# Mamba-2 mixer with gated feed-forward: cumulated decay rows come to all partitions by DMA instead of by pattern matmuls

## The edit

The row cum is stored in scratch as it is, not as two parts. For each pair and each half of the tokens one DMA brings the rows of two heads, broadcast to 128 partitions, into a new SBUF buffer `cb` (512 KB written each time, 16 in a group). ScalarE reads `cb` where it read the PSUM bank. The 256 `spread_` matmuls go, and so do the split of cum in the prologue and the pattern. In SyncE's queue the row loads stand alternately with the weight loads; a row load waits until the decays of the pair before have read that half.

```diff
@@ SyncE, prologue: what is stored
-            sp.wait_ge(s_da, 4)
-            sp.dma_start(d["hl"][0], chi[:, :].bitcast(F32)).then_inc(stored, 16)
-            sp.wait_ge(s_dv, 14)
-            sp.dma_start(d["hl"][1], clo[:, :].bitcast(F32)).then_inc(stored, 16)
+            sp.wait_ge(s_dv, 13)
+            sp.dma_start(d["cum"], cum[:, :]).then_inc(stored, 16)
@@ ScalarE and VectorE, prologue: the split of cum into two fp32r parts
-            act.copy(chi[:, :], cum[:, :]).then_inc(s_da, 1)
...
-            dve.wait_ge(s_da, 4)
-            link(dve.tensor_tensor(clo[:, :], cum[:, :], chi[:, :], ALU.subtract))
-            link(dve.tensor_tensor(cum[:, :], chi[:, :], clo[:, :], ALU.add))
@@ mixer: buffers
-        cg = sb("cg", [P, L], F32R)
+        cb = sb("cb", [P, 2, L])
@@ SyncE
+            def load_cum(g, p, h):
+
+                need(sp, decay, g, 4 * p - 2 + 2 * h)
+                sp.dma_start(cb[:, :, sl(h)], d["cum"][bass.ds(g * GH + 2 * p, 2), sl(h)].unsqueeze(0)
+                             .broadcast_to([P, 2, HALF])).then_inc(cum_in[h][0], 16)
...
-                for s in range(2):
-                    sp.dma_start(cg[s * GH:(s + 1) * GH, :].bitcast(F32), d["hl"][s, bass.ds(g * GH, GH), :])\
-                        .then_inc(sc_in[0], 16)
+                for h in range(2):
+                    load_cum(g, 0, h)
...
-                for n in range(6, NT + AHEAD):
-                    load_w(g, n)
+                load_w(g, 6)
+                load_w(g, 7)
+                for p in range(1, NP):
+                    load_cum(g, p, 0)
+                    load_w(g, 6 + 2 * p)
+                    load_cum(g, p, 1)
+                    if 7 + 2 * p < NT + AHEAD:
+                        load_w(g, 7 + 2 * p)
@@ TensorE (spread_ and its four calls for a pair go)
             def variance(g, back):
                 need(pe, sq_added, g, 2 * NP, back)
-                need(pe, e_done, g, 4 * NP, back)
+                need(pe, var_out, g, 0, back)
...
-            def spread_(g, p, h, a):
-
-                need(pe, e_done, g, 4 * p + 2 * h + a - 1)
-                if (p, h, a) == (0, 0, 0):
-                    need(pe, var_out, g, 0)
-                    need(pe, sc_in, g, 64)
-                did(pe.matmul(bank(spread_bank(a)), one_head[:, 2 * p + a:2 * p + a + 1].broadcast_to([P, P]),
-                              cg[:, sl(h)], start=True, stop=True), spread)
...
                     turn_x(g, p, 0)
-                    spread_(g, p, 1, 0)
                     project(g, 4 + 2 * p, 0)
-                    spread_(g, p, 1, 1)
                     turn_x(g, p, 1)
@@ ScalarE
             def decays(g, p, h, a):
-                need(act, spread, g, 4 * p + 2 * h + a + 1)
+                need(act, cum_in[h], g, 16 * (p + 1))
+                if p == 0:
+                    need(act, out_made, g, 0)
                 need(act, y_intra, g, 2 * p + h - 1)
 
-                cum = bank(spread_bank(a))
                 for c in range(CH):
-                    i = act.activation(lm[:, 2 * h + a, chunk(c)], cum[:, chunk(c)], ACT.Relu,
-                                       bias=sT[:, 0, h * CH + c, 2 * p + a:2 * p + a + 1], scale=-1.0)
+                    cc = h * CH + c
+                    i = act.activation(lm[:, 2 * h + a, chunk(c)], cb[:, a, chunk(cc)], ACT.Relu,
+                                       bias=sT[:, 0, cc, 2 * p + a:2 * p + a + 1], scale=-1.0)
                 did(i, lag)
 
                 need(act, inter_scaled, g, 2 * p + h - 1)
                 rows = slice(a * HP, (a + 1) * HP)
-                did(act.activation(e2[rows, h, :], cum[rows, :], ACT.Exp), e_done)
+                did(act.activation(e2[rows, h, :], cb[rows, a, sl(h)], ACT.Exp), e_done)
```

More of the change, by code:

```diff
@@ L69, in prologue @@
         v, u, w1, lnw, d1, e0, rr = (sb(n, [P, L]) for n in ("dv", "du", "dw", "dln", "dd", "de", "dr"))
-        dt, cum = sb("dt", [P, L]), sb("cum", [P, L])
+        dt = sb("dt", [P, L])
         place = [c["late"]]
@@ L80, in late @@
             return t
-        chi, clo = late("chi", [P, L], F32R), late("clo", [P, L], F32R)
+        cum = late("cum", [P, L])
         cdec = late("cdecp", [P, NC])
@@ L93, in prologue @@
         sm, rs = sb("sm", [P, NC]), sb("rsm", [P, NC])
-        pick = sb("pick", [P, GH])
         s_x = [sem(f"x_loaded{m}") for m in range(NC)]
@@ L154, in _ @@
                 sp.dma_start(w[0][:, n % 2, :], d["wt"][n]).then_inc(s_aw[n % 2], 16)
-            sp.wait_ge(s_da, 4)
-            sp.dma_start(d["hl"][0], chi[:, :].bitcast(F32)).then_inc(stored, 16)
-            sp.wait_ge(s_dv, 14)
-            sp.dma_start(d["hl"][1], clo[:, :].bitcast(F32)).then_inc(stored, 16)
-            sp.wait_ge(s_da, 6)
+            sp.wait_ge(s_dv, 13)
+            sp.dma_start(d["cum"], cum[:, :]).then_inc(stored, 16)
+            sp.wait_ge(s_da, 5)
             sp.dma_start(d["cdec"].rearrange("c h -> h c"), cdec[:, :], allow_slow_non_contiguous=True).then_inc(stored, 16)
@@ L195, in _ @@
             pool.memset(c["ones"][:, :], 1.0).then_inc(s_const, 1)
-            pool.tensor_tensor(pick[:, :], ident[:, 0:GH], ident[:, GH:2 * GH], ALU.add).then_inc(s_const, 1)
-            pool.wait_ge(s_const, 16)
+            pool.wait_ge(s_const, 15)
             pool.affine_select(out=c["tri"][:, :], in_=c["tri"][:, :], compare_op=ALU.is_ge, fill=0.0, base=0,
                                pattern=[[1, P]], channel_multiplier=-1).then_inc(s_const, 1)
-            pool.tensor_copy(c["one_head"][:, :], pick[:, :]).then_inc(s_const, 1)
         @block.tensor
@@ L266, in T_ @@
                 if f == 0:
-                    pe.wait_ge(s_dv, 16)
-                    pe.wait_ge(s_da, 5)
+                    pe.wait_ge(s_dv, 14)
+                    pe.wait_ge(s_da, 4)
                     pe.wait_ge(s_hw, 2)
@@ L331, in _ @@
             act.wait_ge(s_dv, 13)
-            act.copy(chi[:, :], cum[:, :]).then_inc(s_da, 1)
-            act.wait_ge(s_dv, 16)
+            act.wait_ge(s_dv, 14)
             act.activation(d1[:, :], d1[:, :], ACT.Exp).then_inc(s_da, 1)
@@ L482, in mixer @@
         (gT, gT_r), (ow, ow_r) = c["gT"], c["ow"]
-        ident, tri, ones, mhalf, one_head = (c[n] for n in ("ident", "tri", "ones", "mhalf", "one_head"))
+        ident, tri, ones, mhalf = (c[n] for n in ("ident", "tri", "ones", "mhalf"))
         cpar_b, cpar = c["cpar_b"], c["cpar"]
@@ L518, in mixer @@
         w_hi, w_lo = sem("w_hi", NT, AHEAD), sem("w_lo", NT, AHEAD)
-        sc_in, dn_in, ow_in = sem("sc_in", 64), sem("dn_in", 16), sem("ow_in", 16)
+        sc_in, dn_in, ow_in = sem("sc_in", 32), sem("dn_in", 16), sem("ow_in", 16)
+        cum_in = [sem(f"cum_in{h}", 16 * NP) for h in range(2)]
         ow_scaled = sem("ow_scaled", NP)
@@ L528, in mixer @@
         chunk_states, state_step = sem("chunk_states", 2 * NP), sem("state_step", 13 * NP)
-        spread, lag = sem("spread", 4 * NP), sem("lag", 4 * NP)
-        decay, e_done = sem("decay", 4 * NP), sem("e_done", 4 * NP)
+        lag, decay, e_done = sem("lag", 4 * NP), sem("decay", 4 * NP), sem("e_done", 4 * NP)
         m_done, m_done_pool = sem("m_done", 3 * NP), sem("m_done_pool", NP)
@@ L592, in g_low @@
             return gT_r[:, p, chunk(m)]
-        def spread_bank(a):
-            return 4 + a
         block = ctx.enter_context(nc.Block())
@@ L614, in group @@
                 if first:
-                    sp.wait_ge(const[0], 3)
-                    sp.wait_ge(stored, 16 * (4 + NC))
+                    sp.wait_ge(const[0], 2)
+                    sp.wait_ge(stored, 16 * (3 + NC))
                 need(sp, y_done, g, 0)
@@ L658, in _ @@
             pool.memset(raw[:, 0:K - 1], 0.0).then_inc(const[0], 1)
-            pool.memset(cg[:, :].bitcast(F32), 0.0).then_inc(const[0], 1)
             pool.memset(oacc[:, :, :], 0.0).then_inc(const[0], 1)
@@ L719, in group @@
                 low(g, 5)
-                need(pool, sc_in, g, 64)
+                need(pool, sc_in, g, 32)
                 for p in range(NP):
@@ L887, in group @@
                         output(g, m, 1)
-                spread_(g, 0, 0, 0)
-                spread_(g, 0, 0, 1)
                 project(g, 3, 0)
@@ L898, in group @@
                     if p:
-                        spread_(g, p, 0, 0)
-                        spread_(g, p, 0, 1)
                         intra(g, p - 1, 1)
@@ L1045, in group @@
                     tanh_gate(g, 0, 1)
-                need(act, sc_in, g, 64)
+                need(act, sc_in, g, 32)
                 decays(g, 0, 0, 0)
@@ L1242, in group @@
                 silu_gate(g, 0, 1)
-                need(dve, sc_in, g, 64)
+                need(dve, sc_in, g, 32)
                 need(dve, dn_in, g, 16)
@@ L1269, in _ @@
             group(0, True)
-            dve.wait_ge(const[0], 3)
+            dve.wait_ge(const[0], 2)
             with dve.Fori(1, G) as g:
@@ L1290, in build @@
 def build(nc, d):
```

(5 more changed lines are left out.)

## The computation

```python
xn = layernorm(x)                                   # x: 1 x 1024 x 512
proj = xn @ in_proj_w.T                             # gate, xBC, dt; H = 128 heads of 64, G = 8 groups, N = 128
xBC = silu(conv1d(xBC, 4 taps) + conv_b)            # depthwise, along the tokens
dt = softplus(dt + dt_bias)
cum = cumsum(dt * A)                                # within a chunk, per head
Ldec = tril(exp(cum[i] - cum[j]))                   # per head
y_intra = ((C_i . B_j) * Ldec * dt_j) @ x
y_inter = (C_i * exp(cum_i)) @ state carried from the chunk before
y = y_intra + y_inter + D * x
s = rmsnorm_per_group(y * silu(gate)) * norm_w @ out_w.T
return x + s * silu(ffn(xn))                        # ffn: base linear plus 8 low-rank experts, top 2
```

## The kernel as it stood

| | |
|---|---|
| median of 3 runs (lowest, highest) | 1865.74 us (1864.17, 1869.4) |
| the profiled execution, its time and its span | 1870.84 us, 1869.1 us |
| PE, weight loads | busy 1765.4 us (94%), 1449.8 us (78%) |
| DVE | 1492.8 us (80%) |
| ACT | 1211.4 us (65%) |
| POOL | 1070.4 us (57%) |
| granted TensorE clock, mean | 0.988 |
| DMA | 76.28 MB, mean 41 GB/s, 12.4% of 16 engines' span |

### Profiler output for the unedited kernel

How to read it: one execution, slowest core, us unless ns; L and a number is a source line. 1 busy time by engine, 2 the same in 40 slices (tenths; PEclk the granted TensorE clock), 3 DMA queues, 4 the chain that set the end, 5 groups by cost and what they waited for, 6 DMA issues and landing times.

```text
span 1869.1 us, 33087 instructions
## 1 busy us (share of the span) xinstructions
PE 1765.4 (94%) x10240; PEld 1449.8 (78%) x10240; DVE 1492.8 (80%) x2309; ACT 1211.4 (65%) x2607; POOL 1070.4 (57%) x657
## 2 busy tenths in 40 slices
PE   6789999999999999999999999999999998999988
PEld 6578777877788777887788777787778877788767
DVE  7678986789849987589876998588984988758984
ACT  3268773788637785488836776378764787458771
POOL 3237872477616774177733877157851677427873
PEclk9999999999999999999999999999999999999999
DMA  3321100200110000101002001010101001011003
GB/s 108 123 73 29 28 25 10 74 29 29 29 56 30 30 24 22 68 24 29 25 15 74 29 24 28 30 56 29 30 22 63 29 24 30 16 69 29 28 20 123
DMA packets 45083, 76.28 MB, mean 41 GB/s; under 512 B 16736, under 2 KB 18784, under 8 KB 43744
## 3 DMA queue, kind: packets, MB, share of 16 engines
q1 hardware_dynamic: 44896, 73.97, 12.4%
HBM read 67.14 MB, written 6.82 MB: 40 GB/s over the span
## 4 chain that ended last, share of the span: by engine, by line
PE 38%; issue 21%; POOL 19%; DVE 11%; ACT 6%; POOLq 0%; DMA 0%; DVEq 0%; ACTq 0%; SPq 0%
PE ps L796 15%; PE ps L768 15%; DVE acc L1101 7%; POOL wl L664 5%; POOL sqa L694 4%; POOL xdl L670 4%; POOL lm L678 3%; PE ps L844 2%; ACT lm L962 2%; POOL gT L685 2%; PE ps L831 1%; ACT zb L954 1%; DVE prev L1159 1%; PE ps L822 1%; DVE gT_r L1194 1%
## 5 line engine op out<-in xcount | busy, mean ns | idle before, releaser
L768 PE MATMUL ps<-xnT_hi,wh 128*128 128x512 f32 x1152 | 477.6, 415 | 26.4 <-issue 14.3
L768 PE MATMUL ps<-xnT_hi,wl 128*128 128x512 f32 x1152 | 454.6, 395 | 0.0
L768 PE MATMUL ps<-xnT_lo,wh 128*128 128x512 f32 x1152 | 453.7, 394 | 0.0
L1101 DVE SCALAR_TENSOR_TENSOR acc<-raw,cpar,acc 128x1024 f32<-128x1024 f32 x216 | 384.5, 1780 | 51.5 <-ACT acc L944 46.4
L962 ACT ACTIVATE lm<-ps,sTg 128x128 f32<-128x128 f32 x1024 | 290.9, 374 | 111.9 <-PE ps L831 110.5
L685 POOL TENSOR_TENSOR gT<-y,zb 128x512 f32<-128x512 f32 x128 | 242.7, 1896 | 178.9 <-DVE y L1182 178.9
L664 POOL TENSOR_TENSOR wl<-wraw,wh 128x512 fp32r<-128x512 f32 x144 | 251.5, 1746 | 154.5 <-ACT wh L935 154.5
L949 ACT ACTIVATE th<-acc 128x1024 f32<-128x1024 f32 x80 | 84.8, 1060 | 320.6 <-DVE acc L1101 320.6
L670 POOL TENSOR_TENSOR xdl<-xdt,sTg 128x512 f32<-128x512 f32 x128 | 137.2, 1072 | 257.9 <-DVE xdt L1140 257.9
L768 PEld LDWEIGHTS ps<-xnT_hi,wh 128*128 128x128 f32 x1152 | 218.9, 190 | 82.9 <-issue 30.2
L768 PEld LDWEIGHTS ps<-xnT_hi,wl 128*128 128x128 f32 x1152 | 218.7, 190 | 50.4
(11 more groups left out here) (219 smaller groups left out, 3325.2 us busy)
## 6 DMA issues: line engine op xcount, KB each, us to landing
wraw<-wt_in SPq DMA_DIRECT2D x147, 256.0 KB, 2.6
ow<-owt_in SPq DMA_DIRECT2D x8, 2048.0 KB, 7.4
xin<-x_in SPq DMA_DIRECT2D x8, 256.0 KB, 5.1
ffn_factor<-ff SPq DMA_DIRECT2D x8, 256.0 KB, 4.6
xc<-ffn_factor SPq DMA_DIRECT2D x8, 256.0 KB, 2.9
xc<-x_in SPq DMA_DIRECT2D x8, 256.0 KB, 3.0
out<-th SPq DMA_DIRECT2D x8, 256.0 KB, 2.0
token_scalars<-sT SPq DMA_DIRECT2D x1, 1536.0 KB, 5.7
```

The costliest lines, as they stand in the source:

```text
L768: mm = pe.matmul(bank(h), wt[:, n % 3, k * P:(k + 1) * P], xt[:, k, sl(h)], start=i == 0, stop=i == 3 * KT - 1)
L1101: did(dve.scalar_tensor_tensor(acc[:, :], raw[:, K - 1 - k:K - 1 - k + L], par[:, K - 1 - k:K - k], acc[:, :], ALU.mult, ALU.add), conv)
```

## Forecast, written ahead of the run

It took a ScalarE and convolution ring, not busy TensorE, to bound most pairs. 8 x (5.2 - 1.3) = 31 us lost, less perhaps 2 in the prologue, 24 kept: 1890 us, range 1846 to 1912.

## On the chip

Change in run time: +0.84%.

| | before | after |
|---|---|---|
| median (lowest, highest), 4 runs each | 1867.57 us (1864.17, 1869.5) | 1882.91 us (1881.91, 1883.94) |
| ratio, 95% interval | | 1.0084 [1.0065, 1.0103] |
| profiled execution, its span | 1870.84, 1869.1 us | 1883.64, 1881.9 us |
| granted TensorE clock, mean | 0.988 | 0.983 |

The kernel became 0.84% slower, about 15 us. From the page of the changed kernel: busy times, the groups that matter (busy, mean ns | idle before, releaser), and the row loads (count, KB, us to landing).

What follows compares the result with a forecast made beforehand.

Steps and rivals of the forecast that it cites:

- the ring: Loop over pairs: tanh, gates, cast, four decays, take on ScalarE, then the convolution releasing the next tanh; 19.68 us per round.
- 0.18 us of slack: Between take's end at 1045.10 and the convolution's start at 1045.28; a faster TensorE could win no more in a pair.
- The 59 us of matmuls: On TensorE: the 256 removed matmuls cost about 59 us in all, each second one starting 0.23 us after the first.
- the 65 us of waiting for exp: On TensorE: up to 65 us of waiting for ScalarE's exp goes with the 256 removed matmuls.
- A read from SBUF costs 0.04 to 0.055 us more: ScalarE's 20 decay reads per pair, moved from PSUM to SBUF, lengthen a pair by 0.8 to 1.1 us, about 0.75 after slack.
- Seven pairs in a group, 5.2 us: Seven pairs of each group bound by ScalarE and the convolution lose about 0.75 us each, 5.2 us a group.
- The group's start and pair 0 give back 1.3 us: These parts are bound by TensorE and win about 1.3 us a group, five or six matmuls' starts.
- the prologue 2: The prologue, without its split of cum, saves perhaps 2 us.
- The 5 us taken off for pairs that may hide some: Only 24 us of the summed loss was kept, since pairs near a group's ends may hide some.
- Row loads are not waited for: The row loads have most of a pair's time to land and should cost no waiting.
- The strongest other side: Short 128-column reads cost the same from SBUF; pairs win 0.18 us, group starts 1.3, prologue 2: about 1844 us; faster by over 0.3%: 0.22.

## Afterwards

### Why the prediction was right

**The main cause.** ScalarE reads the decay rows from SBUF instead of PSUM, 20 reads in a pair of heads, on the ring of instructions that closes every pair; the kernel took 1882.9 us, where 1890 had been predicted, instead of 1867.6. With the reads put back to PSUM alone, and all else of the change kept, the kernel took 1855.7 us instead of 1882.9, and a pair 19.62 us instead of 20.12.

- *TensorE, 94% busy, is not what the pair waits for: the ring is tanh, gates, cast, four decays, `take`, convolution, with 0.18 us of slack.* Right, but the slack was smaller. 256 matmuls put back into the changed kernel left the pair at 20.13 us and the whole at 1884.5. The 59 us of matmuls and the 65 us of waiting for exp were worth 0.07 us in a pair (19.68 to 19.62 with TensorE relieved and reads from PSUM), and 0.7 us at the start of a group. The 0.18 us was the distance from the end of ScalarE's `acc` to the start of the convolution; 0.10 us of it stays even where VectorE has long been idle (in the changed kernel `acc` ended at 1072.28 and the convolution started at 1072.38), so 0.08 were left to win.
- *A read from SBUF costs 0.04 to 0.055 us more, 0.8 to 1.1 us in a pair, 0.75 after the slack.* Right, at the low end; the sum went by the middle. The starts of ScalarE's instructions show it: from the first of four short reads to the instruction behind them 1.18 us passed with the rows in SBUF and 1.01 with the rows in PSUM, so 0.042 more for each. Over the 20 reads of a pair such steps add 0.80 us.
- But 0.24 us of it came back where nobody had looked. Behind the last exp of the second head's decay the next instruction starts 0.54 us later where it was 0.66 with PSUM reads, twice in a pair. With that the decays took 9.43 us instead of 8.87, ScalarE's part of the ring 14.25 instead of 13.72, and the pair, after 0.08 of slack, 0.44 more. This is the mis-sized term: 0.75 was forecast.
- *Seven pairs in a group, 5.2 us.* Six intervals of a pair at +0.44 and the turn of a group (from its last tanh to the first of the next group) at +0.66: 3.3 us. In the turn the last pair's decays became 0.66 us longer (8.75 to 9.41), since the 0.12 us came back only once there, and all of it was passed on.
- *The group's start and pair 0 give back 1.3 us, the prologue 2.* 0.71 us; and the first tanh of the program came at 90.61 us instead of 92.73, 2.1 earlier (88.7 to 89.6 in the three other runs with the new prologue, so 2 to 4 us).
- The sum by these: 8 x (3.3 - 0.7) - 2 = 19 us, where 8 x (5.2 - 1.3) - 2 = 29 had been worked out and 24 kept; 15 were measured. The loss in the pairs was put too high and the gain at a group's start too high as well, so these two errors offset each other in part. The 5 us taken off for pairs that may hide some made up for half of the 10 us that were still too much, and that was luck: every interval of a pair became 0.41 to 0.44 us longer, so none hid its loss. In the two traces, whose spans lie 12.8 us apart, three long intervals of the kernel before (4.5 us) and the interval from a group's second tanh to its third, which varies from group to group (0.3 us shorter in the mean, about 2 in all), make up the step down from 19; what makes it in the medians stays open.
- *Row loads are not waited for.* Right: with 14 of 16 left out the time was 1882.6 us.
- *The strongest other side: short reads cost no more from SBUF, 1844 us.* That price was given in effect by putting the reads back to PSUM; it gave 1855.7, because a pair gained 0.07 us and not 0.18, and a group's start 0.7 and not 1.3.

### What to carry to other kernels

A busy share of 94% does not say that the engine sets the pace: look for a ring of instructions that follows itself from one repetition to the next without a wait, add it up, and compare it with the period. Then ask of a change what it does to that ring first; here 256 matmuls taken off TensorE were worth almost nothing inside the ring, while about 40 ns more on each of 20 ScalarE reads of a pair cost 27 us. Here the rows that ScalarE reads in many small pieces were better left in PSUM. Read such a price from the distance of starts, not from the profile's durations: the mean duration of a short read went from 374 to 392 ns, which is 18 ns, and the starts moved by 42.

### What the runs showed of the hardware that had not been expected

- Row loads of 2 rows broadcast to 128 partitions (512 KB in 3.9 us from issue to landing) left the engines alone: with 14 of 16 left out, 83 MB moved instead of 142, four of ScalarE's short reads took 1.28 us as with them, and the weight loads landed in 2.6 us instead of 2.7.
- Behind the 512-column exp that ends the second head's decay the next ScalarE instruction started 0.54 us later when the reads ahead came from SBUF, and 0.66 us when they came from PSUM, also where the next one, the copy to `raw`, read PSUM in both. Behind the last pair of a group, where the next instruction reads `cpar_b` in SBUF, it was 0.53 to 0.54 us in both. Behind the first head's exp it was 0.52 us in both. Why was not tried.
